# Convolution stage of a graph network: neighbour sums taken feature by node, degree scales applied from a broadcast row, own rows scaled on ScalarE

## What was changed

Only the branch that these inputs take is changed (the other one gets a wider ring for `xT`). The operands of the neighbour sums change places, so that the sums come out with a feature on each partition and the nodes along the row. The per-node scale now varies along the row: `dinv` is turned once into rows of a new DRAM table `scale_rows`, and each unit loads its 512 scales broadcast to all partitions (`scale_in`). The own rows are scaled by `roots` on ScalarE (four calls for each unit), turned (four transposes) and copied; VectorE multiplies them by the scales, adds twice that to the sums in PSUM, and multiplies by the scales again. The order of the steps and their lags change on all engines.

```diff
--- before.py
+++ after.py
@@ -949,13 +949,17 @@
                 over_chunks(act, chunk)
 
 
-def convolve(nc, k, y, sums, outT, units, nodes):
+def convolve(nc, k, y, sums, outT, scale_rows, units, nodes):
 
 
 
 
     Y, SUMS = by_unit(y), by_unit(sums[0:units * UNIT, :])
     STAT_OWN = 4
+    tiles = units * TILES
+    per = next(q for q in range(P, 0, -TILES) if tiles % q == 0)
+    pieces = tiles // per
+    SCALES = scale_rows.rearrange("(u t) s -> u (t s)", t=TILES)
     last_valid = nodes - (units - 1) * UNIT
     with ExitStack() as stack:
         m = Memory(nc, stack, "conv")
@@ -970,13 +974,19 @@
         (rows_clear, slots_ready, hot_ready, sums_ready, passed) = (
             m.sem(n) for n in ("rows_clear", "slots_ready", "hot_ready", "sums_ready", "passed"))
         own_x = m.sb("own_x", [P, 2, TILES, D])
+        flat_rows = m.sb("flat_rows", [per, pieces, P])
+        scale_in = m.sb("scale_in", [P, RING, UNIT])
+        own_part, sum_part = (m.sb(n, [P, 2, UNIT]) for n in ("own_part", "sum_part"))
         gT = m.sb("gT", [P, 2, UNIT])
-        xT = m.sb("xT", [P, 2, UNIT])
+        xT = m.sb("xT", [P, RING, UNIT])
         o_out = m.sb("o_out", [P, RING, UNIT])
         stats = m.sb("stats", [P, units, 6])
         bn = m.sb("bn", [P, 8])
         g_turned, x_turned, o_ps = (m.ps(n, [P, 2, UNIT]) for n in ("g_turned", "x_turned", "o_ps"))
-        y_loaded, s_loaded, o_stored = (m.sems(n, RING) for n in ("y_loaded", "s_loaded", "o_stored"))
+        y_loaded, s_loaded, o_stored, scale_loaded = (m.sems(n, RING) for n in ("y_loaded", "s_loaded", "o_stored", "scale_loaded"))
+        flat_turned, flat_ready, flat_stored, own_ready, own_turned, xT_ready, own_scaled, sum_scaled, gT_ready = (
+            m.sem(n) for n in ("flat_turned", "flat_ready", "flat_stored", "own_ready", "own_turned", "xT_ready",
+                               "own_scaled", "sum_scaled", "gT_ready"))
         summed, scaled, turned, copied, product, o_ready, measured, bn_own, bn_var, bn_rstd = (
             m.sem(n) for n in ("summed", "scaled", "turned", "copied", "product", "o_ready", "measured", "bn_own", "bn_var", "bn_rstd"))
         with nc.Block() as block:
@@ -995,8 +1005,20 @@
                     sp.wait_ge(o_ready, s.u + 1)
                     sp.dma_start(outT[:, bass.ds(s.u * UNIT, UNIT)], o_out[:, s.slot]).then_inc(o_stored[s.slot], 16)
 
+                def load_own(s):
+                    if late(s, RING):
+                        sp.wait_ge(own_ready, s.u - RING + 1)
+                    sp.dma_start(y_in[:, s.slot], Y[s.u]).then_inc(y_loaded[s.slot], 16)
+
+                def load_scales(s):
+                    if not late(s, 1):
+                        sp.wait_ge(flat_stored, 16)
+                    if late(s, RING):
+                        sp.wait_ge(gT_ready, s.u - RING + 1)
+                    sp.dma_start(scale_in[:, s.slot], SCALES[bass.ds(s.u, 1), :].to_broadcast([P, UNIT])).then_inc(scale_loaded[s.slot], 16)
+
                 with sp.If(k["is_regular"]):
-                    over_units(sp, units, [(4, store), (0, load)])
+                    over_units(sp, units, [(0, load_own), (1, load_scales), (6, store)])
                 with sp.If(k["irregular"]):
                     over_units(sp, units, [(4, store), (0, load_both)])
                 for q in o_stored:
@@ -1015,15 +1037,28 @@
                         dve.wait_ge(rows_loaded[s.slot], s.lap * 16 * CHUNKS)
                     dve.tensor_copy(slot_src[:, s.slot, :], k["slot_src"][:, bass.ds(s.u * CHUNKS, CHUNKS)]).then_inc(slots_ready, 1)
 
-                def scale_made(s):
-                    dve.wait_ge(y_loaded[s.slot], (s.lap + 1) * 16)
+                def scale_own(s):
+                    b = s.slot % 2
+                    dve.wait_ge(xT_ready, s.u + 1)
+                    dve.wait_ge(scale_loaded[s.slot], (s.lap + 1) * 16)
+                    if late(s, 2):
+                        dve.wait_ge(sum_scaled, s.u - 1)
+                    dve.tensor_tensor(own_part[:, b], xT[:, s.slot], scale_in[:, s.slot], ALU.mult).then_inc(own_scaled, 1)
+
+                def scale_sums(s):
+                    b = s.slot % 2
                     dve.wait_ge(sums_ready, s.u + 1)
-                    if late(s, RING):
-                        dve.wait_ge(scaled, (s.u - RING + 1) * 2)
-
-                    dve.scalar_tensor_tensor(s_in[:, s.slot], y_in[:, s.slot], 2.0,
-                                             sum_ps[:, s.slot % 2].rearrange("p (t f) -> p t f", t=TILES), ALU.mult, ALU.add).then_inc(summed, 1)
-                    scale(s)
+                    dve.wait_ge(own_scaled, s.u + 1)
+                    if late(s, 2):
+                        dve.wait_ge(gT_ready, s.u - 1)
+                    dve.scalar_tensor_tensor(sum_part[:, b], own_part[:, b], 2.0, sum_ps[:, b], ALU.mult, ALU.add).then_inc(sum_scaled, 1)
+
+                def join(s):
+                    b = s.slot % 2
+                    dve.wait_ge(sum_scaled, s.u + 1)
+                    if late(s, 2):
+                        dve.wait_ge(product, s.u - 1)
+                    dve.tensor_tensor(gT[:, b], sum_part[:, b], scale_in[:, s.slot], ALU.mult).then_inc(gT_ready, 1)
 
                 def scale_read(s):
                     dve.wait_ge(y_loaded[s.slot], (s.lap + 1) * 16)
@@ -1047,7 +1082,7 @@
 
                 with dve.If(k["is_regular"]):
                     dve.memset(rows[:], 0.0).then_inc(rows_clear, 1)
-                    over_units(dve, units, [(2, one_hot), (4, scale_made), (0, copy_slots), (7, measure)])
+                    over_units(dve, units, [(0, copy_slots), (3, scale_own), (1, one_hot), (4, scale_sums), (6, measure), (4, join)])
                 with dve.If(k["irregular"]):
                     over_units(dve, units, [(2, measure), (0, scale_read)])
 
@@ -1094,24 +1129,44 @@
                         last = pe.transpose(x_turned[:, b, t * P:(t + 1) * P], own_x[:, b, t, :], k["ident"][:])
                     last.then_inc(turned, 1)
 
+                def turn_own(s):
+                    b = s.slot % 2
+                    pe.wait_ge(own_ready, s.u + 1)
+                    if late(s, 2):
+                        pe.wait_ge(xT_ready, s.u - 1)
+                    for t in range(TILES):
+                        last = pe.transpose(x_turned[:, b, t * P:(t + 1) * P], own_x[:, b, t, :], k["ident"][:])
+                    last.then_inc(own_turned, 1)
+
+                def multiply_made(s):
+                    b = s.slot % 2
+                    if late(s, 2):
+                        pe.wait_ge(o_ready, s.u - 1)
+                    pe.matmul(o_ps[:, b], k["rs_folded"][:], xT[:, s.slot], start=True, stop=False)
+                    pe.wait_ge(gT_ready, s.u + 1)
+                    pe.matmul(o_ps[:, b], k["gcn_folded"][:], gT[:, b], start=False, stop=True).then_inc(product, 1)
+
                 def multiply(s):
                     b = s.slot % 2
                     pe.wait_ge(copied, (s.u + 1) * 2)
                     if late(s, 2):
                         pe.wait_ge(o_ready, s.u - 1)
                     pe.matmul(o_ps[:, b], k["gcn_folded"][:], gT[:, b], start=True, stop=False)
-                    pe.matmul(o_ps[:, b], k["rs_folded"][:], xT[:, b], start=False, stop=True).then_inc(product, 1)
+                    pe.matmul(o_ps[:, b], k["rs_folded"][:], xT[:, s.slot], start=False, stop=True).then_inc(product, 1)
 
                 def gather_sums(s):
                     b = s.slot % 2
                     pe.wait_ge(hot_ready, s.u + 1)
                     pe.wait_ge(rows_loaded[s.slot], (s.lap + 1) * 16 * CHUNKS)
                     if late(s, 2):
-                        pe.wait_ge(summed, s.u - 1)
-                    sum_slots(pe, sum_ps[:, b], hot[:, b], rows[:, s.slot]).then_inc(sums_ready, 1)
+                        pe.wait_ge(sum_scaled, s.u - 1)
+                    sum_slots(pe, sum_ps[:, b], rows[:, s.slot], hot[:, b]).then_inc(sums_ready, 1)
 
                 with pe.If(k["is_regular"]):
-                    over_units(pe, units, [(0, gather_sums), (3, multiply), (2, turn)])
+                    for i in range(pieces):
+                        pe.transpose(g_turned[0:per, i % 2, 0:P], k["dinv"][:, i * per:(i + 1) * per], k["ident"][:]).then_inc(flat_turned, 1)
+                        pe.wait_ge(flat_ready, i + 1)
+                    over_units(pe, units, [(0, turn_own), (2, gather_sums), (4, multiply_made)])
                 with pe.If(k["irregular"]):
                     over_units(pe, units, [(1, multiply), (0, turn)])
 
@@ -1123,7 +1178,7 @@
                     if late(s, 2):
                         act.wait_ge(product, s.u - 1)
                     act.activation(gT[:, b], g_turned[:, b], ACT.Copy).then_inc(copied, 1)
-                    act.activation(xT[:, b], x_turned[:, b], ACT.Copy).then_inc(copied, 1)
+                    act.activation(xT[:, s.slot], x_turned[:, b], ACT.Copy).then_inc(copied, 1)
 
```

(30 more changed lines are left out.)

## The computation

```python
xl = _layer_norm(x, ln_g, ln_b)
# _gcn_conv(xl, edge_index, gcn_w, gcn_b), with a further self loop on every node
deg = segment_sum(ones, col)
dinv = where(deg > 0, rsqrt(maximum(deg, 1.0)), 0.0)
norm = dinv[row] * dinv[col]
h = xl @ w
agg = segment_sum(h[row] * norm[:, None], col)
out = agg + gcn_b + xl @ rs_w + rs_b
mu = mean(out, axis=0); var = mean(square(out - mu), axis=0)
out = bn_g * (out - mu) * rsqrt(var + 1e-5) + bn_b
out = where(out >= 0, out, 0.01 * out)
# then x = layernorm(x + out), a second, attention-like layer, and a last norm
```

## Where the time went without the edit

| | |
|---|---|
| time, median of 3 | 4181.11 us (4170.67 to 4185.8) |
| the profiled execution | 4176.87 us, its span 4175.1 us |
| busy over the whole span | PE 81%, DVE 74%, ACT 59%, POOL 61% |
| the convolution | about 660 to 1525 us of the span, slices 7 to 14 of 40 |
| busy there, 1000 to 1200 us | PE 200.00, DVE 140.82, ACT 81.55, POOL 149.14 us |

### One profiled run, no edit

The page is one execution under the profiler, slowest core; times in us unless marked ns, Lnnn a source line. Parts: engine busy times, 40 slices in busy tenths (PEclk is TensorE's granted clock), DMA queues, the critical chain, the costliest instruction groups (busy, mean ns, idle before and its releaser), DMA issues. The chain is left out here.

```text
span 4175.1 us, 91764 instructions
## 1 busy us (share of the span) xinstructions
PE 3366.0 (81%) x21387; PEld 2571.8 (62%) x21387; DVE 3099.2 (74%) x9904; ACT 2450.1 (59%) x5003; POOL 2558.7 (61%) x3011
## 2 busy tenths in 40 slices
PE   0011116999999968999999989999999999999993
PEld 0011114777777747888888867766666666676672
DVE  3977775777767768888888827877777778777785
ACT  0035563444444437888888845766676667666676
POOL 3024346777777737777777855766666656566663
PEclk9999999999999989999999989999999999999996
DMA  1047774555555547888888744555555555555552
GB/s 58 1 163 250 263 253 146 152 154 152 153 152 151 151 148 256 300 297 297 298 297 299 275 165 138 173 160 167 158 167 157 168 157 163 159 168 156 166 167 89
DMA packets 434621, 766.51 MB, mean 184 GB/s; under 512 B 64778, under 2 KB 91384, under 8 KB 434316
## 3 DMA queue, kind: packets, MB, share of 16 engines
q1 hardware_dynamic: 395676, 711.00, 50.8%
q0 software_dynamic: 38752, 53.67, 6.3%
HBM read 481.33 MB, written 308.58 MB: 189 GB/s over the span
## 5 line engine op out<-in xcount | busy, mean ns | idle before, releaser
L1075 POOL DMA_INDIRECT conv_rows<-messages,conv_slot_src x588 | 635.6, 1081 | 221.9 <-issue 159.8
L1774 POOL DMA_INDIRECT att_rows<-h,att_slot_src x588 | 645.2, 1097 | 181.1 <-issue 135.3
L1134 ACT ACTIVATE conv_o_out<-conv_o_ps,k_conv_b 128x512 f32<-128x512 f32 x196 | 134.7, 687 | 475.8 <-PE conv_o_ps L1103 475.8
L795 POOL TENSOR_SCALAR msg_y_out<-msg_x_in,msg_inverse,msg_offset 128x128 f32<-128x128 f32 x196 | 162.0, 839 | 378.0 <-DVE msg_offset L757 378.0
L1929 ACT ACTIVATE att_n1n<-att_n,att_small,att_guess 128x128 f32<-128x128 f32 x784 | 339.5, 482 | 41.0 <-POOL att_scaled L1805 41.0
L1942 ACT ACTIVATE att_out_sb<-att_n,att_small,att_guess 128x128 f32<-128x128 f32 x784 | 337.4, 483 | 8.0 <-DVE att_small L2073 8.0
L1024 DVE SCALAR_TENSOR_TENSOR conv_s_in<-conv_y_in,conv_sum_ps 128x512 f32<-128x512 f32 x196 | 134.7, 687 | 241.4 <-DMA conv_y_in<-messages 241.4
L811 PE MATMUL msg_edges<-msg_ones,msg_hot 96*128 96x1 bf16 x588 | 46.9, 172 | 328.4 <-DVE msg_hot L738 328.4
L1392 POOL TENSOR_SCALAR emb_x_out<-emb_mixed,emb_small 128x128 f32<-128x128 f32 x392 | 221.6, 573 | 136.5 <-DVE emb_small L1356 136.5
L1401 POOL TENSOR_TENSOR emb_x_biased<-emb_x_out,k_bt_row 128x512 f32<-128x512 f32 x196 | 248.7, 1269 | 72.0 <-DVE emb_x_out L1365 70.6
L1905 ACT ACTIVATE att_hidden<-att_pre,c_be 128x384 f32<-128x384 f32 x196 | 114.0, 582 | 292.5 <-PE att_pre L1844 292.5
(11 more groups left out here) (216 smaller groups left out, 10755.7 us busy)
## 6 DMA issues: line engine op xcount, KB each, us to landing
msg_x_in<-in_x SPq DMA_DIRECT2D x49, 1024.0 KB
messages<-msg_y_out SPq DMA_DIRECT2D x49, 1024.0 KB, 5.1
conv_y_in<-messages SPq DMA_DIRECT2D x196, 256.0 KB, 3.3
outT<-conv_o_out SPq DMA_DIRECT2D x196, 256.0 KB, 2.1
emb_x_in<-in_x SPq DMA_DIRECT2D x196, 256.0 KB
emb_o_in<-outT SPq DMA_DIRECT2D x196, 256.0 KB, 2.9
x<-emb_x_biased SPq DMA_DIRECT2D x196, 256.0 KB, 2.3
h<-emb_h_out SPq DMA_DIRECT2D x196, 256.0 KB, 2.1
```

Of the source, the lines that this page charges most:

```text
L1075: pool.indirect_dma_start(out=rows[:, s.slot, t, :], out_offset=None, in_=y, in_offset=bass.IndirectOffsetOnAxis(ap=slot_src[:, s.slot, t: ...
L1774: pool.indirect_dma_start(out=rows[:, s.slot, c, :], out_offset=None, in_=h, in_offset=bass.IndirectOffsetOnAxis(ap=slot_src[:, at:at + 1] ...
```

## Expected

The prediction took TensorE (3.89 us a unit) and GpSimd's gathers (3.90 us) to bound the convolution, 3.93 us with friction. 196 x (3.93 - 4.32) = -76 us, plus 8 us one-off, gave 4181 - 68 = 4113 us, range 4090 to 4190 us.

## Measured

Faster: a run takes 3.9% less time than it did.

| | before | after |
|---|---|---|
| time, median | 4178.64 us (4170.67 to 4185.8) | 4013.61 us (4006.46 to 4023.29) |
| ratio | | 0.9607, 95% interval 0.958 to 0.9634 |
| span of the profiled execution | 4175.1 us | 4021.4 us |
| convolution, first to last bias pass | 682.1 to 1523.2: 841.1 us | 687.7 to 1500.3: 812.6 us |
| second layer, first to last normed output | 2611.2 to 4164.1: 1552.9 us | 2587.2 to 4010.4: 1423.2 us |

The account below looks back on a forecast made before the run.

Parts of the forecast that it names:

- all else stays: Outside the convolution: no change of time counted; the forecast was 4181 - 68 = 4113 us, from the convolution's terms alone.
- a longer chain of hand-overs: Convolution: VectorE stays behind TensorE, 4.5 us a unit instead of 4.32, kernel 4224 us; chance of slower 0.12.
- TensorE's saving: Convolution: four of eight 128x128 transposes go, saving 0.43 us a unit, so TensorE wants 3.89 us instead of 4.32.
- GpSimd as the next limit: Convolution: three gathers a unit, starting 1.30 us apart, take 3.90 us; with friction a unit takes 3.93 us.
- the added traffic: Convolution: the broadcast row adds a 256 KB load a unit, 153 GB/s becoming about 235, share near 0.8.
- The one-off work: Before the scale rows' first use: turning the scales into rows, storing and reading them back adds an estimated 8 us.
- The sum: Whole kernel: 196 x (3.93 - 4.32) = -76 us, plus 8 us of one-off work, so 4181 - 68 = 4113 us.

## Afterwards

### Why the prediction was wrong: most of the gain came from a loop that the change does not touch

**The main cause.** The changed kernel took 4013.61 us instead of 4178.64, 165 us less. About 130 us of it come from the second layer, through the place of VectorE's code alone. Before, instructions were fetched in every round of its loop of 337 instructions: 90 fetches of 8 KB in 1200 us, five a round. In the round that was read, VectorE stood still at the turn, for 2.1 and 2.8 us, while three of them came in; TensorE, which had waited 2.25 us for VectorE's result, then had a granted clock of 0.50 for 6.8 us. A round of eight units took 6.9 us more than after the change, and 19 rounds run in the loop (152 of the 196 units): 131 us. How the 6.9 us split between the waits and the clock is not shown. The change made VectorE's code of the convolution 19 instructions longer, and 3 fetches were left in 1200 us. With 19 instructions that never run put into the kernel before, and nothing else, it took 4048.54 us, 0.9694 of its time (0.9677 to 0.971). With the changed kernel's loops moved back by 19 instructions the second layer went from 1423.2 to 1550.8 us again, and the kernel to 4119.87 us. Shifted by 128 instructions the kernel before stayed slow, at 4181.14 us, so moving the code further on does not help by itself: what counts is where the loop lies against something that comes round again. That these are blocks of the size of a packet fits, and no run shows more of them. Why five packets are fetched a round, and why 19 instructions further on none is, stays open.

The Trainium skill, "Runtime: NRT & Kernel Launch", section "Instruction fetch mechanics", says that most engines hold 32 KiB of instructions, 512 of them, in blocks of 16 KiB, and that a taken branch whose target is not in the current window makes the engine wait for a fetch. From these figures an estimate is 64 bytes for one instruction and 128 of them to a packet of 8 KB. The wait at the turn of the loop, and that it depends on where the loop lies, agree with these traces; the blocks of 16 KiB do not, since this queue's packets are 8 KB, come one by one some 3 us apart, and a shift by 128 instructions changed nothing. The measurement decides.

**The step that failed: all else stays.** The prediction took the time outside the convolution as unchanged, in its forecast and in its rival (a longer chain of hand-overs, 4.5 us a unit) alike. Both looked at one stage only, and so put at nothing the term that measured 130 us. The trace before had the sign: 90 fetches in a steady loop, and waits of VectorE at "issue" of up to 3.1 us. The same loop 19 instructions further on made 2 or 3 fetches in as long a stretch. That the kernel got faster, as forecast, is owed for the most part to this and not to the step that the forecast was built on.

**TensorE's saving: right.** The prediction said that four transposes fewer save 0.43 us of 4.32 us and leave 3.89. After, the steps of TensorE's unit, each at its shortest start-to-start distance, add up to 3.88 us (0.44 for the transposes, 0.76 and 0.86 for the sums, 0.96 and 0.86 for the products). No run got down to it: the shortest unit, as a mean over the stage, was 3.96 us (772.8 / 195).

**GpSimd as the next limit: right in kind, mis-sized.** The prediction took three gathers at 1.30 us, 3.90 us, from the distance of two gathers that nothing had held. But the mean of a gather before was 1.081 us, in the costliest group of the profile's page, and three times (1.081 + 0.30) is 4.14 us:

```profile
L1075 POOL DMA_INDIRECT conv_rows<-messages,conv_slot_src x588 | 635.6, 1081 | 221.9 <-issue 159.8
```

After it was 1.106 us in the window of 800 to 1300 us, and 3 x 1.406 = 4.22 us is the unit that was measured there, instead of the 3.93 forecast. GpSimd waited for another engine in 6.1 us of these 500 only. Over the whole stage the convolution gave 0.15 us a unit and not 0.39: 841.1 to 812.6 us between its bias passes. With two gathers a unit this stretch fell to 777.8 us and GpSimd waited 212.9 us of 500 for others. With the broadcast load cut to 16 columns the kernel did not get faster (4037.11 us), so the added traffic does not set the pace; the traffic itself came as the prediction had worked it out, (153 x 4.32 + 262) / 4.22 = 219 GB/s for the unit that was measured, against 218.

**What stretches a gather** is a pass of VectorE on two SBUF operands: of 498 gathers of the changed kernel 155 took more than 1.05 us, and all of them began within such a pass and ended 0.86 to 0.89 us after it. None of 109 that began within a pass as long with one operand in PSUM was stretched. With the small integer copy of the slot numbers, the first suspect, moved to ScalarE, the mean stayed at 1.098 us and the kernel at 4018.83 us. The Trainium skill, "SBUF — State Buffer", section "SBUF: two separate sides", says that VectorE with two SBUF inputs and a GpSimd operation that reads SBUF hold one pair of ports against each other, and that the one that starts first blocks the other wholly. For a gather that begins within such a pass the traces agree (three began in its first 0.05 us and took 1.00 us; those passes took 0.59 to 0.63 us instead of 0.56). The other way round they do not: of the changed kernel's `conv_gT` passes the 80 that began during a gather took 0.674 us in the median, and the 86 others 0.678.

**The one-off work: near in size.** Turning, storing and reading back the scale rows was put at 8 us, without a working. From the first gather to the first bias pass it is now 29.1 us (658.6 to 687.7), and was 22.5 us (659.6 to 682.1): 6.6 us more. How much of this is the scale rows and how much the longer chain of steps was not separated.

**The sum.** The change without the placement is worth 4048.54 - 4013.61 = 35 us, with VectorE's later loops at the later place in both kernels; with them at the earlier place in both it is 4178.78 - 4119.87 = 59 us, between 38 and 73 by its interval. The prediction had 68 (76 for the unit, less the 8). The gap between 35 and 59 lies in the convolution: the same code, at the same place, had 181 stretched gathers of 588 in one kernel and 73 in the other, and took 812.6 and 772.8 us. Why their starts fall otherwise against VectorE's passes was not settled; that 130 us come from placement does not hang on it, as the second layer's own times show.

### What to carry to other kernels

Before a change in one stage is priced, look whether steady loops elsewhere fetch instructions: any edit that moves code ahead of them can be worth more than the edit itself, in either direction. To judge an edit, hold the later loops' places fixed, with instructions in a branch that never runs, and compare stage by stage. The floor of an engine is taken from the mean of its rows in the stage with its gaps, not from the distance of two undisturbed instructions, and after a bottleneck is relieved the next one is asked what stretches it.

### What the runs showed of the hardware

- A loop of 337 VectorE instructions cost 6.9 us more in a round of eight units (1000 us held 117 units before, 8.55 us each, and 130 after, 7.69 us) where instructions were fetched in it, five packets of 8 KB a round, than 19 instructions further on, where hardly any were.
- The mean clock granted to TensorE was 0.95 in the loop with these stalls and 1.00 in the same loop without them, at busy times of 187.92 and 195.79 us of 200. In the round read it was 0.50 (1.2 GHz) for 6.8 us, right after a wait of 2.25 us for VectorE; there two matmuls of 384 columns for `att_pre` and the next two started 1.44 us apart, and 0.75 us apart at a clock of 1.00.
- An indirect gather's record on GpSimd was 1.00 us, 0.30 us apart from the next. Of 214 that began within a VectorE pass on two SBUF operands 155 were stretched, to as much as 1.54 us, and ended 0.86 to 0.89 us after that pass; of 109 that began within a pass that reads PSUM none was.
